# Gathers ahead of the last degree roots, roots in pieces in layer 0, an earlier row store, and separate store semaphores in a two-layer graph network kernel

**Profile.** One profiled execution on the slowest core, in us unless ns is written; L12 is line 12 of the kernel. 1 busy time (PEld: TensorE's weight loads), 2 busy tenths in 40 slices (PEclk: granted clock), 3 DMA queues, 4 the chain that ended last, 5 costly groups with the idle time before them and its releaser, 6 DMA issues.

```text
span 1719.3 us, 48428 instructions
## 1 busy us (share of the span) xinstructions
PE 1578.1 (92%) x11098; PEld 1303.1 (76%) x11098; DVE 1530.9 (89%) x7638; ACT 1170.5 (68%) x3562; POOL 1238.7 (72%) x1432
## 2 busy tenths in 40 slices
PE   2659999869999999999999969999999999999996
PEld 1545555558999899998999858888888888888884
DVE  8879999869888888888888859999999999999997
ACT  1426767525666666666666648888888888888887
POOL 5008999966777777777777557888888888888873
PEclk8559999989999999999999979999999999999998
DMA  1000000047887888887888644444444444444442
GB/s 46 1 1 1 0 0 0 1 108 179 205 203 200 200 206 206 204 204 196 206 205 206 160 111 126 129 133 129 129 129 128 128 129 129 129 129 129 128 130 71
DMA packets 368589, 217.20 MB, mean 126 GB/s; under 512 B 31345, under 2 KB 348384, under 8 KB 368554
## 3 DMA queue, kind: packets, MB, share of 16 engines
q1 hardware_dynamic: 340967, 190.69, 43.7%
q0 software_dynamic: 26656, 25.81, 6.0%
q10 hardware_dynamic: 931, 0.30, 0.1%
HBM read 158.32 MB, written 77.27 MB: 137 GB/s over the span
## 4 chain that ended last, share of the span: by engine, by line
PE 48%; DVE 20%; POOL 12%; issue 10%; ACT 6%; DVEq 2%; DMA 1%; ACTq 0%; POOLq 0%; SPq 0%
PE psum L1645 9%; PE psum L1661 7%; DVE nat_area L1279 7%; POOL src_oh L665 6%; ACT sort_area L1978 5%; PE psum L1620 5%; PE psum L1732 4%; PE psum L1627 4%; POOL dinv L671 4%; PE psum L1633 3%; PE psum L1636 3%; DVE sort_area L1290 3%; PE psum L1725 3%; PE psum L1718 3%; DVE stats L1317 2%
## 5 line engine op out<-in xcount | busy, mean ns | idle before, releaser
L720 POOL DMA_INDIRECT gx<-h_scratch,gidx x392 | 438.6, 1119 | 118.4 <-issue 97.2
L720 POOL DMA_INDIRECT gx<-in_x,gidx x294 | 325.7, 1108 | 91.0 <-issue 58.6
L1967 ACT ACTIVATE sort_area<-psum,gates 128x128 f32<-128x128 f32 x1176 | 314.7, 400 | 3.2
L1279 DVE SCALAR_TENSOR_TENSOR nat_area<-psum,vec 128x128 f16<-128x128 f32 x1176 | 255.5, 285 | 0.3 <-PE psum L1732 0.3
L1645 PE MATMUL psum<-wz,xT 128*128 128x256 f32 x784 | 190.3, 386 | 3.9 <-DVE res L1147 2.1
L665 POOL TENSOR_SCALAR src_oh<-iota,sort_s 128x128 f16<-128x128 f32 x200 | 122.1, 618 | 99.4 <-ACT sort_s L1848 99.4
L1745 PE MATMUL psum<-sort_area,ident 128*128 128x512 f32 x392 | 186.5, 599 | 6.6 <-ACT sort_area L1967 6.6
L1881 ACT ACTIVATE p<-psum,rc 128x128 f32<-128x128 f32 x392 | 112.1, 369 | 92.7 <-PE psum L1661 92.7
L1661 PEld LDWEIGHTS psum<-s1T,oh 128*128 128x128 f32 (+1 forms) x1176 | 147.0, 192 | 25.1 <-issue 0.6
L1645 PEld LDWEIGHTS psum<-wz,xT 128*128 128x128 f32 x784 | 141.6, 191 | 19.9 <-issue 4.5
L1718 PE MATMUL psum<-oh,gx 128*128 128x128 f32 x784 | 152.7, 277 | 3.6 <-DMA gx<-h_scratch,gidx 3.6
(11 more groups left out here) (381 smaller groups left out, 4232.0 us busy)
## 6 DMA issues: line engine op xcount, KB each, us to landing
h_scratch<-h2g SPq DMA_DIRECT2D x97, 258.0 KB, 4.2
xg<-in_x SPq DMA_DIRECT2D x97, 256.0 KB
xT<-in_xT SPq DMA_DIRECT2D x97, 256.0 KB
h_scratch<-h1g SPq DMA_DIRECT2D x97, 256.0 KB, 3.6
h1g<-h_scratch SPq DMA_DIRECT2D x97, 256.0 KB
out<-sort_area SPq DMA_DIRECT2D x97, 256.0 KB, 2.2
h2g<-h_scratch SPq DMA_DIRECT2D x49, 258.0 KB
sort_area<-h_scratch SPq DMA_DIRECT2D x48, 258.0 KB
```

Of the source, the lines that this page charges most:

```text
L720: nc.gpsimd.indirect_dma_start(out=gx[0:rows, s, t, :], out_offset=None, in_=table, in_offset=bass.IndirectOffsetOnAxis(ap=gidx[0:rows, s, ...
L1279: last = v.scalar_tensor_tensor(dot_junk[:, k, t, :], bank(2 + 3 * s + k)[:, t * P:(t + 1) * P], 0.0, vec[:, k * D:(k + 1) * D], ALU.max, ...
L1967: last = a.activation(ay[:, k, t, :], bank(2 + 3 * s + k)[:, t * P:(t + 1) * P], ACT.Relu, scale=gates[:, k, t:t + 1])
```

**Old kernel.**

- median of 3 runs: 1722.49 us (1721.56 to 1724.74)
- the profiled execution: 1721.08 us, span 1719.3 us
- busy, share of the span: PE 92%, VectorE 89%, ScalarE 68%, GpSimd 72%
- granted TensorE clock, mean: 0.952 of full speed
- layer 0, a step in the middle: about 6.29 us
- TensorE idle before the first transposes of layer 0: 8.90 us
- TensorE idle between the layers: 14.99 us
- GpSimd power of -0.5: 4 columns 1.05 us, 12 columns 2.29 us
- ScalarE table load at the first sigmoid of layer 1: 1.28 us, at 1014.87 us

**Reference program.**

```python
# layer 0
h = x @ W_neigh.T + b_neigh
h_src = h[src]
new_h = concat([h_src, abs(h[dst] - h_src)]) @ W_edge.T + b_edge
s = (h + segment_sum(new_h, dst)) / max(cnt, 1)
x1 = layernorm(x + concat([x, s]) @ W_lin.T + b_lin)
# layer 1
dinv = deg ** -0.5                      # degree of each node, a self loop added
agg(h) = segment_sum(dinv[row] * dinv[col] * h[row], col)
H_hp, H_lp, H_i = relu(h_hp - agg(h_hp)), relu(agg(h_lp)), relu(x1 @ W_i.T + b_i)
z = sum of sigmoid(H_k @ w_k + b_k) * H_k over the three
out = layernorm(x1 + z)
```

**Modification.**

- GpSimd takes 8 columns of the roots behind the sort instead of 92, issues the gathers of groups 0 and 1, and takes the other 84 columns in 12 pieces of 7, one behind the root of each of the steps 0 to 11 of layer 0.
- The degree without the root is kept (`degree`); the products with `dinv` are formed per group. `rstd_q` is now `rstd_n * degree`, so it waits for `rstd_n`.
- The transposes of the slot rows, their copy and so their store come ahead of the packing of the local rows.
- The stores of `h1g` and `h2g` have a semaphore each; ScalarE waits only for the `h2g` ones, GpSimd, before layer 1, only for the `h1g` ones, VectorE and the end of layer 0 for both.
- ScalarE runs one sigmoid of one element before layer 1.

```diff
             # SyncE, layer 0 step
                     for a, b in group_parts(h2_d, g - 2, h2g[:, s]):
-                        sp.dma_start(a, b).then_inc(h1_st[s], 16)
+                        sp.dma_start(a, b).then_inc(h2_st[s], 16)
...
             # GpSimd
-            roots(slice(rounds * RW, NT), NT - rounds * RW).then_inc(dinv_rdy, 1)
+            EARLY = rounds * RW + 8
+            RS = (NT - EARLY) // 12
+            roots(slice(rounds * RW, EARLY), 8).then_inc(dinv_rdy, 1)
...
+            for g in range(2):
+                gathers(g, g % 2, x_d, SL, TJ, gat, gidx_rdy)
             pool.wait_ge(flagged, 1)
...
-            for g in range(3):
-                gathers(g, g % 2, x_d, SL, TJ, gat, gidx_rdy)
+            gathers(2, 0, x_d, SL, TJ, gat, gidx_rdy)
             for g in range(4):
                 l0_step(g, g % 2)
-            with pool.Fori(2, NG // 2 - 2) as i:
+                roots(slice(EARLY + g * RS, EARLY + (g + 1) * RS), RS)
+            with pool.Fori(2, 6) as i:
+                for s in range(2):
+                    l0_step(2 * i + s, s)
+                    roots(bass.ds(i * (2 * RS) + (EARLY + s * RS), RS), RS)
+            with pool.Fori(6, NG // 2 - 2) as i:
                 for s in range(2):
                     l0_step(2 * i + s, s)
...
             for s in range(2):
-                pool.wait_ge(h1_st[s], 32 * (NG // 2 + (LAST_PARTS - 1) * s))
+                pool.wait_ge(h1_st[s], 16 * (NG // 2 + (LAST_PARTS - 1) * s))
...
             # VectorE: the two copies to statT, moved ahead of the wait for pk_loc
+            dve.wait_ge(statT_ps, 1)
...
+            v.tensor_copy(statT[0:rest, NT // P, :], locT[0:rest, NT // P, :]).then_inc(statT_sb, 1)
             dve.wait_ge(pk_loc, 1)
...
-                L(v.tensor_scalar(slot_f[:], n_in[:], self_n[:, 0:1], None, ALU.add))
-                L(v.tensor_tensor(sdeg[:], slot_f[:], dinv[:], ALU.mult))
-                L(v.tensor_scalar(epsdeg[:], slot_f[:], EPS, None, ALU.mult))
+                L(v.tensor_scalar(degree[:], n_in[:], self_n[:, 0:1], None, ALU.add))
+                L(v.tensor_scalar(epdegree[:], degree[:], EPS, None, ALU.mult))
...
                 v.tensor_tensor(rstd_n[:], rstd_o[:, s], dinv[:, col], ALU.mult).then_inc(scale0, 1)
-                v.tensor_tensor(rstd_q[:], rstd_o[:, s], sdeg[:, col], ALU.mult).then_inc(scale0, 1)
+                dve.wait_ge(scale0, 3 * g + 1)
+                v.tensor_tensor(rstd_q[:], rstd_n[:], degree[:, col], ALU.mult).then_inc(scale0, 1)
                 dve.wait_ge(scale0, 3 * g + 2)
...
                     dve.wait_ge(h1_st[s], stores)
+                    dve.wait_ge(h2_st[s], stores)
                 v.tensor_scalar(h1g[:, s, :, D - 1], dinv[:, col], 1.0, None, ALU.mult)
-                v.tensor_copy(h2g[:, s, :, D], sdeg[:, col])
+                v.tensor_tensor(h2g[:, s, :, D], degree[:, col], dinv[:, col], ALU.mult)
...
             # TensorE: the transposes to bank(4) with statT_ps, moved ahead of the 12 products of pk_loc
...
             # ScalarE
-                        act.wait_ge(h1_st[s], stores)
+                        act.wait_ge(h2_st[s], stores)
...
+            a.activation(gates[0:1, 0, 0:1], ones[0:1, 0:1], ACT.Sigmoid).then_inc(table_in, 1)
+            act.wait_ge(table_in, 1)
             l1_copyh(0)
```

More of the change, by code:

```diff
@@ L182, in build @@
         self_n = sb("self_n", [P, 1])
-        sdeg = sb("sdeg", [P, NT])
-        epsdeg = sb("epsdeg", [P, NT])
+        degree = sb("degree", [P, NT])
+        epdegree = sb("epdegree", [P, NT])
         rc = sb("rc", [P, NT])
@@ L356, in build @@
         h1_st = [sem(f"l0_rows_stored{s}") for s in range(2)]
+        h2_st = [sem(f"l0_own_rows_stored{s}") for s in range(2)]
         scale0 = sem("l0_scales_ready")
@@ L377, in build @@
         gate_rdy = sem("l1_gates_ready")
+        table_in = sem("l1_gate_table_loaded")
         ay2_rdy = sem("l1_own_gated_ready")
@@ L556, in _ @@
             for s in range(2):
-                sp.wait_ge(h1_st[s], 32 * (NG // 2 + (LAST_PARTS - 1) * s))
+                sp.wait_ge(h1_st[s], 16 * (NG // 2 + (LAST_PARTS - 1) * s))
+                sp.wait_ge(h2_st[s], 16 * (NG // 2 + (LAST_PARTS - 1) * s))
             with sp.If(general > 0):
@@ L680, in _, with gathers @@
                 roots(bass.ds(i * RW, RW), RW)
-            roots(slice(rounds * RW, NT), NT - rounds * RW).then_inc(dinv_rdy, 1)
+            EARLY = rounds * RW + 8
+            RS = (NT - EARLY) // 12
+            roots(slice(rounds * RW, EARLY), 8).then_inc(dinv_rdy, 1)
+            assert EARLY + 12 * RS == NT
+            def gathers(g, s, table, rows, cols, sems, ready):
+                pool.wait_ge(ready, g + 1)
+                if not isinstance(g, int):
+                    nc.gpsimd.tensor_tensor(spare[0:1, s:s + 1], ones[0:1, 0:1], ones[0:1, 0:1], ALU.add)
+                for t in range(cols):
+                    nc.gpsimd.indirect_dma_start(out=gx[0:rows, s, t, :], out_offset=None, in_=table,
+                                                 in_offset=bass.IndirectOffsetOnAxis(ap=gidx[0:rows, s, t:t + 1], axis=0),
+                                                 bounds_check=last_node, oob_is_err=False).then_inc(sems[s], 16)
+            for g in range(2):
+                gathers(g, g % 2, x_d, SL, TJ, gat, gidx_rdy)
             pool.wait_ge(flagged, 1)
@@ L686, in _ @@
                 pool.wait_ge(gen_deg, 1)
-                nc.gpsimd.tensor_tensor(dinv[:], slot_f[:], slot_hi[:], ALU.pow).then_inc(dinv_rdy, 1)
+                nc.gpsimd.tensor_copy(dinv[:, EARLY:NT], slot_f[:, EARLY:NT])
+                nc.gpsimd.tensor_tensor(dinv[:, 0:EARLY], slot_f[:, 0:EARLY], slot_hi[:, 0:EARLY], ALU.pow).then_inc(dinv_rdy, 1)
             def take(idx_count, count):
@@ L713, in _ @@
                     pool.wait_ge(g_sct, 16 * k + 16)
[L715 to L722, removed]
             def l0_rstds(g, s):
@@ L999, in _ @@
                 l0_indices(g, g)
+            dve.wait_ge(statT_ps, 1)
+            rest = NT % P
+            locT = bank(4).rearrange("p (b n) -> p b n", b=4)
+            v.tensor_copy(statT[:, 0:NT // P, :], locT[:, 0:NT // P, :])
+            v.tensor_copy(statT[0:rest, NT // P, :], locT[0:rest, NT // P, :]).then_inc(statT_sb, 1)
             dve.wait_ge(pk_loc, 1)
@@ L1005, in _ @@
             v.tensor_scalar(own2[:], ident[:], self_n[:, 0:1], None, ALU.mult).then_inc(own2_rdy, 1)
[L1006 to L1010, removed]
             dve.wait_ge(reserved, 1)
@@ L1211, in _ @@
                 more_setup()
-            l0_step(4, 0, 4, 32)
+            l0_step(4, 0, 4, 16)
             table1_rows()
-            l0_step(5, 1, 4, 32)
+            l0_step(5, 1, 4, 16)
             with dve.Fori(3, NG // 2 - 2) as i:
                 for s in range(2):
-                    l0_step(2 * i + s, s, i + 2, 32 * i - 32)
+                    l0_step(2 * i + s, s, i + 2, 16 * i - 16)
             for g in range(NG - 4, NG + 2):
-                l0_step(g, g % 2, g // 2 + 2, 32 * (g // 2 - 1))
+                l0_step(g, g % 2, g // 2 + 2, 16 * (g // 2 - 1))
             with dve.If(general > 0):
@@ L1330, in l1_var @@
                     dve.wait_ge(rstd1, g)
-                v.tensor_tensor(vare[:], mv[:, :, 1], epsdeg[:, bass.ds(g * TG, TG)], ALU.add).then_inc(var1, 1)
+                v.tensor_tensor(vare[:], mv[:, :, 1], epdegree[:, bass.ds(g * TG, TG)], ALU.add).then_inc(var1, 1)
             def l1_shift(g, s):
@@ L1550, in _ @@
             last.then_inc(pk_idx, 1)
-            pe.wait_ge(stat_rdy, 2)
+            NB4 = -(-NT // P)
+            for b in range(NB4):
+                n = min(P, NT - b * P)
+                if b == 0:
+                    pe.wait_ge(stat_rdy, 2)
+                last = nc.tensor.transpose(bank(4)[0:n, P * b:P * (b + 1)], loc0[:, b * P:b * P + n], ident[:])
+            last.then_inc(statT_ps, 1)
             for k in range(6):
@@ L1554, in _ @@
             last.then_inc(pk_loc, 1)
[L1555 to L1559, removed]
             pe.wait_ge(flagged, 1)
@@ L1938, in _ @@
                 for s in range(2):
-                    l0_step(2 * i + s, s, 32 * i - 32)
+                    l0_step(2 * i + s, s, 16 * i - 16)
             for g in range(NG - 4, NG + 2):
-                l0_step(g, g % 2, 32 * (g // 2 - 1))
+                l0_step(g, g % 2, 16 * (g // 2 - 1))
             def l1_copyh(g):
```

**Effect.** New time over old: 1.0064, so slower.

| | before | after |
|---|---|---|
| median | 1724.74 us (5 runs, 1721.56 to 1728.19) | 1737.84 us (5 runs, 1735.54 to 1738.09) |
| ratio | | 1.0064, 95% interval 1.0048 to 1.0081 |
| profiled execution, span | 1719.3 us | 1736.0 us |

What follows compares the result with a forecast made beforehand. The prediction took layer 0's loop, where TensorE waits for VectorE's difference, as what the added wait lengthens. It summed 1722.5 - 9.3 + 8 + 3 to about 1724 and, as the wait might partly hide, expected 1723.5 us, range 1715 to 1730.

Steps and rivals of the forecast that it cites:

- this loop had almost nothing to spare: Layer 0 loop: the edge product's weight load waits 0.21 us for the difference every other step; otherwise almost no slack.
- 0.11 us a step: Layer 0 loop: rstd_q's new wait for rstd_n costs 0.08 to 0.11 us over some 90 steps, 8 us.
- the forecast's upper case: Layer 0: every step pays the wait in full and GpSimd falls further behind, 1729 us; chance of slower overall 0.33.
- The way into layer 0: Before layer 0's first product of differences: earlier gathers and a slot rows' store 3.3 us sooner gain 7 us.
- The pieces of the root: GpSimd, layer 0 steps 5 to 11: 7-column roots of 1.5 us cost 3.8 us, less 0.9 slack: 3 us.
- The hand-over between the layers: Between layers 0 and 1: waiting for the h1 stores alone gains about 1 us.
- The sigmoid table: Layer 1's start: preloading the sigmoid table takes out 1.3 us.
- its three places: Way into layer 0, sigmoid preload and h1-store wait: 7, 1.3 and about 1 us, together 9.3 us less.
- no change: Whole kernel: likeliest time 1723.5 us, no change that matters; chance 0.40 of ending within 0.2%.

**Why the prediction was wrong: the wait was found, and its price was half of the real one.**

**The main cause.** The changed kernel is 13 us slower by the medians (1737.84 against 1724.74 us) because VectorE's `rstd_q = rstd_n * degree` now waits for `rstd_n`, the operation directly ahead of it. With this one wait put into the old kernel, and nothing else, the kernel took 1739.34 us beside 1726.63; with the whole change kept but the dependence taken out by an early `degree * dinv`, it took 1720.32 us. So the wait costs 13 to 18 us, and without it the rest of the change would have made the kernel some 6 us faster. The layer 0 step was 6.306 us before, 6.500 with the change, 6.493 with the wait alone and 6.304 with the dependence removed; 98 steps of 0.194 us are 19 us.

**Why so short a wait shows.** The steps form a loop: TensorE's scatter, ScalarE's scaled copy, VectorE's residual, statistics, scales and difference, then TensorE's edge product and the next scatter. The forecast said that this loop had almost nothing to spare although TensorE looked fully busy. That held: the weight load of the edge product waited for the difference 32 times between 500 and 900 us before, and 61 times after.

**The step that failed: 0.11 us a step.** The forecast took the cost from `shift_q`, which starts 0.19 us after the `rstd_q` it waits for, less the 0.07 us without a wait, and allowed 0.08 to 0.11 us a step, 8 us in all. In the loop the new gap was 0.28 us, so 0.20 us more, and the step grew by 0.194 us: 16.3 us between groups 12 and 97 alone. Even the forecast's upper case, with every step paying in full, was 1729 us, because in full meant 0.11 us. The gap of the neighbouring wait was not a good measure of this one. In the last steps of layer 0, which are written out and have constants to wait for, the changed kernel shows the 0.19 us that the forecast assumed:

```profile
989.31 0.15 DVE L1182 TENSOR_TENSOR rstd_n<-rstd_o,dinv 128x4 f32<-128x4 f32 x1
989.50 0.16 DVE L1184 TENSOR_TENSOR rstd_q<-rstd_n,degree 128x4 f32<-128x4 f32 x1
```

So about half of the 0.20 us came with the loop's form of the wait. In the loop VectorE's sequencer does a register operation for `rstd_q` (the row DVEq ALU_OP below: count, ns, first and last start in us). In the kernel before it did so 0.4 us ahead of `rstd_n`, which started at 611.44:

```profile
L1170 DVEq ALU_OP  x1: 40/40/40, 611.1 to 611.1; - x1
L1170 DVE TENSOR_TENSOR rstd_q<-rstd_o,sdeg x1: 157/157/157, 611.5 to 611.5; 128x4 f32<-128x4 f32 x1
```

In the changed kernel the new wait stands on this register operation, so that it comes only when `rstd_n`, started at 606.81, is done:

```profile
L1184 DVEq ALU_OP  x1: 40/40/40, 607.0 to 607.0; - x1
L1184 DVE TENSOR_TENSOR rstd_q<-rstd_n,degree x1: 164/164/164, 607.1 to 607.1; 128x4 f32<-128x4 f32 x1
```

It starts 0.19 us behind `rstd_n`, as `rstd_q` itself does in the written-out steps, where the trace has no such operation, and `rstd_q` starts 0.085 us behind it. With a wait put into the same place of the old kernel that was already met, the register operation again ran ahead of `rstd_n`, the gap stayed at 0.07 us and the time at 1724.23 us beside 1726.63. `shift_q` waits in the same loop for a register value too, but its register operation comes ahead of the wait, and it starts only 0.19 to 0.20 us behind `rstd_q`. That was the wait which the forecast measured. No run moved the register operation alone, so this split of the 0.20 us is read from the traces and not shown by an experiment.

The Trainium skill, page "VectorE: DVE Perf Modes", section "The DRAIN you can't avoid", says of eight copies in a row, which took 13.88 us together with a semaphore behind each and with one behind the last alone, that the semaphore "costs nothing extra here". This case's trace does not agree for operations of 0.15 us: without a wait the second starts 0.07 us after the first, with an unmet one 0.18 to 0.28 us. The measurement decides.

**The way into layer 0: 7 us forecast, 6.1 measured.** The forecast was that the first gathers, which before ended last, would start early, and that the slot rows' load, behind a store issued 3.3 us sooner, would then end last. The mechanism was right. The first gather went out when its indices were written, and the slot rows' load ended last. Before it was the gathers:

```profile
357.88 0.86 PE L1611 MATMUL psum<-ident,gx 126*128 126x126 f32 x3 [8.90 <-DMA gx<-in_x,gidx]
```

Counted from the last 12-column root behind the sort, the slot rows' store was issued 3.4 us sooner (9.8 us instead of 13.3). But their load was issued only 2.5 us sooner (16.0 us instead of 18.6), which is the 0.9 us that are missing, and the first product of differences came 6.1 us sooner.

**The pieces of the root: 3 us forecast, about right alone, less beside the wait.** The forecast was that the 12 roots of 7 columns, of 1.5 us each, put GpSimd behind by 0.55 us a step, less 0.9 us of slack. A piece took 1.48 us, and GpSimd had no idle time left in those steps. With the pieces but without the dependence, each of the six steps between the variance roots of groups 5 and 11 took 0.68 us more than before (6.97 instead of 6.29), and the step behind them took 0.9 us less: 3.2 us in all. The two costs overlap, as both can't set the pace of one step; the forecast added them up. These six steps took 6.9 us with both, 7.0 with the pieces alone and 6.5 with the dependence alone. So without the pieces the changed kernel's stretch from the first product of differences to group 12 was only 2.4 us shorter, 101.9 us instead of 104.3. The 4.8 us that this stretch grew are no clean measure: the two traces of the old kernel with a wait put in, which have no pieces, show 101.2 us (unmet) and 101.7 (met), where the kernel before shows 99.5.

**The hand-over between the layers: 1 us forecast, nothing measured.** GpSimd now waits for the stores of `h1g` alone, and it did issue its first layer 1 gather sooner, 5.9 us after the last variance root instead of 7.4. But the first product with the gathered rows began no sooner. Before, and then after, first gather, fourth gather and product:

```profile
998.07 1.10 POOL L720 DMA_INDIRECT gx<-h_scratch,gidx  x1 [6.34 <-DMA h_scratch<-h2g]
...
1002.10 1.00 POOL L720 DMA_INDIRECT gx<-h_scratch,gidx  x1 [0.30 <-issue]
...
1005.26 0.77 PE L1718 MATMUL psum<-oh,gx 128*128 128x128 f32 x2 [3.62 <-DMA gx<-h_scratch,gidx]
```

```profile
1016.27 1.10 POOL L694 DMA_INDIRECT gx<-h_scratch,gidx  x1 [4.88 <-DMA h_scratch<-h1g]
...
1020.30 1.00 POOL L694 DMA_INDIRECT gx<-h_scratch,gidx  x1 [0.30 <-issue]
...
1025.08 0.77 PE L1734 MATMUL psum<-oh,gx 128*128 128x128 f32 x2 [3.37 <-DMA gx<-h_scratch,gidx]
```

From the fourth gather's issue to the product it took 3.2 us before and 4.8 after. From the last variance root to layer 1's first own-row product, the three traces with the new hand-over (the whole change, and it without the dependence or without the pieces) show 15.3, 15.1 and 15.0 us and the three with the old one 15.1, 15.4 and 15.2. SyncE's loads of rows for layer 1, which come behind the stores of `h2g` too, were issued 6.6 us after that root before and 7.1 after, so no sooner; and from 9 to 13 us after it all DMA engines were busy in both (mean share 1.00 and 1.06, by the profile's account). That the gathers land behind these loads fits this, but no run took the loads away, and the cause stays open.

**The sigmoid table: 1.3 us forecast, 1.2 us at the first gate, 0.6 at the first apply.** The load moved out of the way, to a time when ScalarE idled:

```profile
1013.81 1.28 ACT L2006 ACT_TABLE_LOAD   x1
```

The stretch from the first own-row product to ScalarE's first apply took 27.1, 26.9 and 27.3 us in the three traces with it, and 27.9, 27.9 and 27.3 in the three without: 0.6 us by the means. ScalarE's first scaling by a gate, which comes behind the first sigmoid and ahead of that apply, shows nearly the whole load: 9.1, 9.0 and 9.4 us behind the same product with the early load and 10.6, 10.6 and 10.0 without, 1.2 us by the means. Half of it is lost again on the way to the first apply.

**What no term covered.** The sort loop took 195.5 us after and 191.1 before, with the same code. The kernel before with the wait alone showed 193.0 us, with the met wait 193.9, the change without the dependence 195.5 and without the pieces 191.9. With one trace of each, 4 us of scatter can't be told from an effect of the change: the two traces with the pieces are the longest, though the pieces run only after the sort, and the one with all of the change but them lies near the kernel before. Layer 1, from its first to its last apply, took 681.1 us before, 678.7 after and 678.2 in the old kernel with the wait alone, so the 2.4 us are within what unchanged code shows. The main cause rests on the steps of layer 0 and on the timed runs, not on the spans.

So of the forecast, 9.3 us off and 11 us on, the trace has 6.7 us off in its three places (6.1, 0.8, and 0.2 lost), and 21 us on in layer 0 (4.8 + 16.3). The wrong size of one term, 0.2 and not 0.1 us over some 90 steps, is 10 of the 14 us between the forecast of 1723.5 us and the measured time, and turned "no change" into 0.64% slower. Another 2 us are the kernel before, whose median was 1722.49 us over the three runs that the forecast started from and 1724.74 over five.

**What to carry to other kernels.**

Where engines hand work round in a loop that is just as long as the busiest engine's step, price every new dependence between two short operations of one engine by the number of steps, and take its price from a range: here 0.12 to 0.21 us for an operation of 0.15 us, where independent ones overlap. In a loop, look whether a register operation stands behind the wait. A product of two values known long before should be formed in a gap of the step, not in the chain: moving it there was worth 17.5 us and made a slower kernel a faster one. Work moved onto an engine that has slack in the average needs slack in the very steps that receive it.

**What the runs showed of the hardware.**

- On VectorE an operation that waited for the 0.15 us operation directly ahead started 0.18 to 0.20 us behind that operation's start in most steps, both with constants and in the loop where the register operation came ahead of the wait. Where the sequencer's register operation itself waited, it was 0.28 us: 0.19 us to the register operation and 0.085 us from there. Without a wait, or with one already met, it was 0.07 us in the median.
- GpSimd's power took 1.05 us on 4 columns, 1.48 us on 7 and 2.29 us on 12.
- The same sort code took 191.1 to 195.5 us in six traces. The granted clock was 1.00 from 160 to 320 us in all of them, but the waiting differed: in that window ScalarE waited 10.1 and 15.5 us for VectorE's `rank_oh` in the two shortest, 24.8 and 30.1 us in the traces of 193.9 and 193.0, and 40.6 and 41.7 us in the two longest, while its wait for GpSimd's `src_oh` was 24.2 us in the shortest and 11.3 and 11.2 us in the two longest. What decides between such patterns is open.
